# Decoder layer on eight cores: every transfer listed in the order table, bulk loads in steps 0 to 6, projection weights in two halves

**Profiler page.** How to read it: one execution, slowest core, us unless ns; L and a number is a source line. 1 busy time by engine, 2 the same in 40 slices (tenths; PEclk the granted TensorE clock), 3 DMA queues, 4 the chain that set the end, 5 groups by cost and what they waited for, 6 DMA issues and landing times.

```text
span 350.6 us, 8486 instructions; the slowest of 8 cores (341.6 to 350.6 us)
## 1 busy us (share of the span) xinstructions
PE 322.0 (92%) x2852; PEld 291.6 (83%) x2852; DVE 236.9 (68%) x978; ACT 201.1 (57%) x690; POOL 123.0 (35%) x136
## 2 busy tenths in 40 slices
PE   1599699999999999999989999999899997979994
PEld 1488589999888898899978999989798986969993
DVE  0667558756866597648856776776767869674775
ACT  0767358846686278556636796286559744671110
POOL 2025242321433235243222335443415535245232
PEclk9999989999999999999999999999999999889999
DMA  6968864756301034142100142132000000000001
GB/s 178 304 196 234 257 179 153 241 130 183 117 3 63 21 102 152 60 122 90 63 3 0 60 124 66 56 120 93 2 2 1 2 3 31 2 0 2 1 2 60
DMA packets 20055, 30.45 MB, mean 87 GB/s; under 512 B 2230, under 2 KB 9910, under 8 KB 20014
## 3 DMA queue, kind: packets, MB, share of 16 engines
q1 hardware_dynamic: 20014, 29.93, 27.9%
HBM read 19.96 MB, written 9.96 MB: 85 GB/s over the span
## 4 chain that ended last, share of the span: by engine, by line
PE 67%; DVE 8%; issue 6%; DMA 6%; ACT 4%; POOL 4%; SPq 2%; POOLq 0%; DVEq 0%; ACTq 0%
PE ps_f L565 9%; PE ps_f L566 8%; PE ps_f L567 8%; PE ps_t L795 8%; PE ps_s L780 7%; PE ps_mo L635 6%; PE ps_mo L621 5%; PE ps_av L818 4%; PE ps_av L824 3%; DMA at<-in_wq 3%; POOL prob L1353 2%; ACT prob L930 2%; PE ps_f L676 2%; PE ps_s L621 2%; DMA bias<-bias_scratch 1%
## 5 line engine op out<-in xcount | busy, mean ns | idle before, releaser
L930 ACT ACTIVATE prob<-prob,low 128x128 f32<-128x128 f32 x256 | 100.3, 393 | 70.0 <-DVE low L1243 69.4
L1353 POOL TENSOR_TENSOR prob<-prob,inv 128x512 f32<-128x512 f32 x64 | 68.0, 1063 | 142.5 <-DVE inv L1252 142.5
L1266 DVE COPY prob_t<-ps_t 128x512 f32<-128x512 f32 x64 | 44.0, 687 | 19.2 <-PE ps_t L795 17.2
L930 ACT ACTIVATION_READ_ACCUMULATOR prob<-prob,low 128x1 f32 x256 | 48.3, 189 | 0.0
L795 PE MATMUL ps_t<-const,prob 128*128 128x128 f32 x256 | 41.7, 287 | 3.8 <-POOL prob L1353 3.1
L1243 DVE CUSTOM_DVE_ANT_0 prob<-ps_s,bias 128x128 f32<-128x128 f32 x128 | 29.3, 285 | 13.9 <-PE ps_s L780 9.7
L795 PEld LDWEIGHTS ps_t<-const,prob 128*128 128x128 f32 x256 | 28.6, 143 | 11.2 <-POOL prob L1353 7.0
L1243 DVE CUSTOM_DVE_ANT_0 prob<-ps_s,const 128x128 f32<-128x128 f32 x128 | 29.5, 286 | 9.0 <-PE ps_s L780 8.8
L635 PE MATMUL ps_mo<-wp_s,at 128*128 128x256 f32 x128 | 29.3, 381 | 0.7 <-ACT at L947 0.7
L635 PEld LDWEIGHTS ps_mo<-wp_s,at 128*128 128x128 f32 x128 | 23.7, 190 | 4.1 <-ACT at L947 0.9
L1060 DVE TENSOR_TENSOR c_s<-const,ps_f 128x512 f32<-128x512 f32 x32 | 21.6, 677 | 5.8 <-PE ps_f L676 4.9
(11 more groups left out here) (192 smaller groups left out, 898.8 us busy)
## 6 DMA issues: line engine op xcount, KB each, us to landing
bias_scratch<-c_s SPq DMA_DIRECT2D x32, 256.0 KB, 2.4
bias<-bias_scratch SPq DMA_DIRECT2D x32, 256.0 KB, 3.2
raw<-in_x_t SPq DMA_DIRECT2D x4, 256.0 KB, 3.1
at<-in_wv SPq DMA_DIRECT2D x2, 512.0 KB, 5.5
wp_s<-in_wproj SPq DMA_DIRECT2D x1, 1024.0 KB, 8.5
raw<-in_ctx_t SPq DMA_DIRECT2D x4, 256.0 KB, 3.1
xn<-in_x SPq DMA_DIRECT2D x4, 256.0 KB, 3.1
x<-in_wfc_t SPq DMA_DIRECT2D x4, 256.0 KB, 3.5
```

The costliest lines, as they stand in the source:

```text
L930: nc.scalar.activation(p[:, h * T:(h + 1) * T], p[:, h * T:(h + 1) * T], ACT.Exp, bias=low[k % 2][:, h:h + 1], scale=-1.0, accum_out=total ...
L1266: nc.vector.tensor_copy(prob_t[k % 2][:, :], TP[:, :]).then_inc(prob_out[kind], 1)
L1353: nc.gpsimd.tensor_tensor(p, p, inv[k % 2][:, :].unsqueeze(2).to_broadcast([P, 4, T]), ALU.mult).then_inc(normed[kind], 1)
```

**Old kernel.**

| | before |
|---|---|
| time, median of 3 runs | 353.46 us (352.44 to 353.81) |
| profiled execution: its time, and span of its slowest core (3) | 352.43 us, 350.6 us |
| spans of the 8 cores | 345.2, 347.4, 342.4, 350.6, 341.6, 347.5, 344.9, 345.8 us |
| granted TensorE clock, cores 3 and 4 | 0.984, 0.998 |
| TensorE, VectorE, ScalarE, GpSimd busy | 92%, 68%, 57%, 35% |
| DMA | 30.45 MB, 87 GB/s over the span |

**Task.**

```python
Q, K, V = heads(X @ Wq + bq), heads(X @ Wk), heads(X @ Wv)        # 16 heads of 64
R = (X @ Wr + br).reshape(b, t, h, nb)                            # nb = 10
D_ntT = where(valid, b_nd[:, clip(d, 0, maxlen - 1)], 0.0)        # d = t - p, valid: d >= 0
extra = einsum('bhtn,ntp->bhtp', R, D_ntT)
logits = einsum('bhtd,bhpd->bhtp', Q, K) / sqrt(dq) + bias + extra
A = einsum('bhtp,bhpd->bhtd', softmax(logits), V) @ Wproj + bproj
x = layernorm(x + A)
x = layernorm(x + cross_attention(x, ctx))
x = layernorm(x + experts(x))
```

**Patch.** Every transfer becomes an item of the table: `TX/n` loads raw input n, `TW/n` stage weight n, `TC/n` a constant (0 `br`, 1 `b_diag`, 2 `consts`, 3 `bq`, 4 `bproj`, 5 `xwo_t`, 6 and 7 the halves of `wproj`, 8 the padding of the scratch), `BW` and `BR` write and read the bias. The order stays what it was except for the bulk behind step -2: `TW/7` and `TW/8` stay there, `bproj` goes to step 0, the halves of `wproj` to the ends of steps 1 and 3, `xwo_t` to step 6. TensorE waits for both halves before the first self-attention output projection, in step 9. Items of the other engines are not moved. The diff, cut to steps up to 6 (from step 7 on only `BW`, `BR`, `TX`, `TW` are written in where their transfers were issued before):

```diff
@@ -50,58 +50,67 @@
 STEPS = {
-    -7: ("XS@0 RS/0@0 R/0@0 SPLIT/0@0 SPLIT/1@0 CONST/0@0 LW/5@0 CONST/1@0 SPLIT/2@0 R/1@0", "", ""),
-    -6: ("Q/0@0 RS/1@0 C/0@0", "RS/2@0 LW/6@0", ""),
-    -4: ("C/1@0", "C/2@0 SPLIT/4@0", "Q/1@0 R/3@0"),
-    -3: ("K/0@0", "LX@0 C/3@0", "SPLIT/5@0 K/1@0"),
-    -2: ("", "C/4@0", "SPLIT/6@0"),
-    -1: ("", "SCORE Q/2@0 K/2@0", ""),
-    0: ("V/0@0", "XS@1 RS/3@0 C/5@0", "Q/3@0"),
-    1: ("SCORE C/6@0 R/0@1", "R/1@1 RS/0@1", ""),
-    2: ("V/1@0 C/7@0 K/3@0 WEIGH", "", "LDX@0"),
-    3: ("SCORE SPLIT/7@0 SPLIT/8@0 C/0@1", "C/1@1 V/2@0", ""),
-    4: ("RS/1@1 Q/0@1 SPLIT/9@0", "R/2@1 RS/2@1 K/0@1 WEIGH", "SPLIT/10@0"),
-    5: ("", "C/2@1 SCORE CS@0 Q/1@1", ""),
-    6: ("SPLIT/11@0 SPLIT/12@0", "V/3@0 C/3@1 WEIGH", ""),
-...
+    -7: (
+        "TX/0@0 TW/0@0 TC/0@0 TC/2@0 TC/1@0 TW/1@0 TW/2@0 TC/3@0 TW/3@0 TW/4@0 TC/8@0 XS@0 RS/0@0 R/0@0 "
+        "SPLIT/0@0 SPLIT/1@0 CONST/0@0 TW/5@0 CONST/1@0 SPLIT/2@0 R/1@0",
+        "",
+        "",
+    ),
+    -6: ("Q/0@0 RS/1@0 C/0@0 BW/0@0", "RS/2@0 TW/6@0", ""),
+    -4: ("C/1@0 BW/1@0", "C/2@0 BW/2@0 SPLIT/4@0", "Q/1@0 R/3@0"),
+    -3: ("BR/0@0 K/0@0", "TX/1@0 C/3@0 BW/3@0", "SPLIT/5@0 K/1@0"),
+    -2: ("BR/1@0", "C/4@0 BW/4@0", "SPLIT/6@0 TW/7@0 TW/8@0"),
+    -1: ("BR/2@0", "SCORE Q/2@0 K/2@0", ""),
+    0: ("BR/3@0 V/0@0 TC/4@0", "XS@1 TX/2@0 RS/3@0 C/5@0 BW/5@0", "Q/3@0"),
+    1: ("BR/4@0 SCORE C/6@0 BW/6@0 R/0@1", "R/1@1 RS/0@1", "TC/6@0"),
+    2: ("BR/5@0 V/1@0 C/7@0 BW/7@0 K/3@0 WEIGH", "", "LDX@0"),
+    3: ("BR/6@0 SCORE SPLIT/7@0 TW/9@0 SPLIT/8@0 TW/10@0 C/0@1 BW/0@1", "C/1@1 BW/1@1 V/2@0", "TC/7@0"),
+    4: ("BR/7@0 RS/1@1 Q/0@1 SPLIT/9@0 TW/11@0", "R/2@1 RS/2@1 K/0@1 WEIGH", "SPLIT/10@0 TW/12@0"),
+    5: ("BR/0@1", "C/2@1 BW/2@1 SCORE CS@0 TX/3@0 Q/1@1", ""),
+    6: ("BR/1@1 SPLIT/11@0 TW/13@0 SPLIT/12@0 TW/14@0", "V/3@0 C/3@1 BW/3@1 WEIGH", "TC/5@0"),
+...
@@ -473,45 +482,61 @@
                 src, done = (xt_g[g], ld_xt) if what == "XS" else (ct_g[g], ld_ct)
                 sp.dma_start(raw[:, :].rearrange("p (k n) -> p k n", k=KC), src).then_inc(done, 16)
 
-            load_raw(raw_users[0])
-            load_w(0)
-            sp.dma_start(br_s[0:R3, :], br[:, :]).then_inc(ld_br, 16)
-            sp.dma_start(const[:, :], consts[:, :]).then_inc(ld_const, 16)
-            sp.dma_start(c_s[0][0:R3, :], b_diag[:, :]).then_inc(ld_toep, 16)
-            load_w(1)
-            load_w(2)
-            sp.dma_start(bq_s[:, :], bq[:, :]).then_inc(ld_bq, 16)
-            load_w(3)
-            load_w(4)
-
-            sp.wait_ge(const_pool, 1)
-            sp.dma_start(scratch[:, :].rearrange("k (t w) -> t k w", w=ROW)[:, :, 4 * T:ROW],
-                         prob_t[1][:, 0:T].unsqueeze(1).to_broadcast([P, 8, T])).then_inc(pad_w, 16)
+            def bias_read(it):
+                _, m, g = it
+                sp.wait_ge(bias_w[m], 16 * (g + 1))
+                passed(sp, sp_passed)
+                need(sp, masked["A"], 4 * (8 * g + m - 3) + 4)
+                if g == 0 and m == 0:
+                    sp.wait_ge(pad_w, 16)
+                sp.dma_start(bias[(8 * g + m) % 3][:, :],
+                             scratch[m, T - 1:T - 1 + T * (ROW - 1)].rearrange("(t w) -> t w", w=ROW - 1)[:, 0:4 * T]
+                             ).then_inc(bias_r[m], 16)
+
+            def bias_write(it):
+                _, n, g = it
+                sp.wait_ge(ev["C"], 8 * g + n + 1)
+                passed(sp, sp_passed)
+                need(sp, bias_r[n], 16 * g)
+                sp.dma_start(scratch[n, :].rearrange("(t w) -> t w", w=ROW)[:, 0:4 * T], c_s[n % 2][:, :]).then_inc(bias_w[n], 16)
+
+            def load_const(n):
+                if n == 0:
+                    sp.dma_start(br_s[0:R3, :], br[:, :]).then_inc(ld_br, 16)
+                elif n == 1:
+                    sp.dma_start(c_s[0][0:R3, :], b_diag[:, :]).then_inc(ld_toep, 16)
+                elif n == 2:
+                    sp.dma_start(const[:, :], consts[:, :]).then_inc(ld_const, 16)
+                elif n == 3:
+                    sp.dma_start(bq_s[:, :], bq[:, :]).then_inc(ld_bq, 16)
+                elif n == 4:
+                    sp.dma_start(bproj_s[:, :], bproj.rearrange("(a n) -> a n", a=1).to_broadcast([P, E])).then_inc(ld_bproj, 16)
+                elif n == 5:
+                    sp.dma_start(wo_s[:, :].rearrange("p (c n) -> p c n", n=E),
+                                 xwo_t.rearrange("(c p) n -> p c n", p=P)).then_inc(ld_wo, 16)
+                elif n == 8:
+                    sp.wait_ge(const_pool, 1)
+                    sp.dma_start(scratch[:, :].rearrange("k (t w) -> t k w", w=ROW)[:, :, 4 * T:ROW],
+                                 prob_t[1][:, 0:T].unsqueeze(1).to_broadcast([P, 8, T])).then_inc(pad_w, 16)
+                else:
+                    h = HD // P // 2
+                    c = (n - 6) * h
+                    sp.dma_start(wp_s[:, c * E:(c + h) * E].rearrange("p (c n) -> p c n", n=E),
+                                 wproj.rearrange("(c p) n -> p c n", p=P)[:, c:c + h, :]).then_inc(ld_wp, 16)
 
             for t in range(FIRST, END):
-                ahead = slot(t + 3)
-                if ahead and ahead[0] == "A":
-
-                    _, g, m = ahead
-                    sp.wait_ge(bias_w[m], 16 * (g + 1))
-                    passed(sp, sp_passed)
-                    need(sp, masked["A"], 4 * (8 * g + m - 3) + 4)
-                    if g == 0 and m == 0:
-                        sp.wait_ge(pad_w, 16)
-                    sp.dma_start(bias[(8 * g + m) % 3][:, :],
-                                 scratch[m, T - 1:T - 1 + T * (ROW - 1)].rearrange("(t w) -> t w", w=ROW - 1)[:, 0:4 * T]
-                                 ).then_inc(bias_r[m], 16)
                 for it in [it for part in table.get(t, ([], [], [])) for it in part]:
                     what, n, g = it
-                    if what in ("XS", "CS") and raw_users[0] != it != raw_users[-1]:
-                        load_raw(raw_users[raw_users.index(it) + 1])
-                    elif what == "C":
-
-                        sp.wait_ge(ev["C"], 8 * g + n + 1)
-                        passed(sp, sp_passed)
-                        need(sp, bias_r[n], 16 * g)
-                        sp.dma_start(scratch[n, :].rearrange("(t w) -> t w", w=ROW)[:, 0:4 * T],
-                                     c_s[n % 2][:, :]).then_inc(bias_w[n], 16)
+                    if what == "TX":
+                        load_raw(raw_users[n])
+                    elif what == "TW":
+                        load_w(n)
+                    elif what == "TC":
+                        load_const(n)
+                    elif what == "BW":
+                        bias_write(it)
+                    elif what == "BR":
+                        bias_read(it)
                     elif what == "LDX":
                         back = before(xn_users, it)
                         if back:
@@ -526,21 +551,6 @@
                         sp.wait_ge(ln_done[2], g + n + 1)
                         sp.dma_start(out_g[g][:, ss[0]:ss[-1] + 1, :],
                                      x3_of(g)[:, ss[0] * E:(ss[-1] + 1) * E].rearrange("p (s e) -> p s e", e=E)).then_inc(st_out, 16)
-                    elif what == "SPLIT" and EARLY <= n < NW - 2:
-                        load_w(n + 2)
-                    elif what == "LW":
-                        load_w(n)
-                    elif what == "LX":
-                        load_raw(raw_users[1])
-                if t == -2:
-
-                    sp.dma_start(wp_s[:, :].rearrange("p (c n) -> p c n", n=E),
-                                 wproj.rearrange("(c p) n -> p c n", p=P)).then_inc(ld_wp, 16)
-                    sp.dma_start(wo_s[:, :].rearrange("p (c n) -> p c n", n=E),
-                                 xwo_t.rearrange("(c p) n -> p c n", p=P)).then_inc(ld_wo, 16)
-                    sp.dma_start(bproj_s[:, :], bproj.rearrange("(a n) -> a n", a=1).to_broadcast([P, E])).then_inc(ld_bproj, 16)
-                    load_w(EARLY)
-                    load_w(EARLY + 1)
             sp.wait_ge(st_out, 16 * (NG + 1))
 
 
@@ -630,7 +640,7 @@
                     if n == 0:
                         free_mob(it)
                         if g == 0:
-                            te.wait_ge(ld_wp, 16)
+                            te.wait_ge(ld_wp, 32)
                     for c in range(8):
                         last = nc.tensor.matmul(MOB[:, n * E:(n + 1) * E], at[:, c * N2 + n * T:c * N2 + (n + 1) * T],
                                                 wp_s[:, c * E:(c + 1) * E], start=c == 0, stop=c == 7)
```

More of the change, by code:

```diff
@@ L52 @@
 STEPS = {
[19 rows of a table removed]
-    12: ("", "WEIGH", ""),
+    -7: (
[4 more added lines that the diff above has]
+    ),
[19 rows of a table added]
     13: ("R/0@2 SCORE X1L@0", "", ""),
     14: ("", "QX@0 WEIGH RS/0@2", ""),
-    15: ("V/3@1 SCORE", "", "R/1@2 C/0@2"),
[1 row of a table added]
     16: ("VX@0", "RS/1@2 WEIGH", ""),
```

(19 more changed lines are left out.)

**Forecast.** TensorE was taken to bound the kernel, busy 92% of the span. A 3.3 us gap plus 1.7 us of clock gave at most 5.0 us; less about 1 us, about 3.9 us, so 349.5 us, range 346.0 to 353.8 us.

**After the run.** The edit saved 1.5% of the run time.

| | before | after |
|---|---|---|
| time, median (4 runs each) | 353.63 us | 347.84 us (346.86 to 348.89) |
| ratio | | 0.9846, 95% interval 0.9815 to 0.9877 |
| profiled execution: time, span of its slowest core | 352.43 us, 350.6 us (core 3) | 348.56 us, 346.6 us (core 2) |
| spans of the 8 cores: lowest, mean, highest | 341.6, 345.7, 350.6 us | 339.9, 343.4, 346.6 us |

A forecast was written before the change was run, and what follows sets the result against it.

The forecast's parts named there:

- its gap at 42 us: TensorE on core 3 stands still for 3.28 us around 42 us, because a bias read issued behind five bulk loads lands late.
- the 8.9 us: Landing time of one bias read; counted from about 33 us it gives 41.9 us, when VectorE's masking starts again.
- full score banks: During the 3.28 us gap the score banks stay full, and TensorE's filler work hangs on items behind the masking.
- The clock behind the gap is 0.66 and costs 1.7 us: In the 5 us after TensorE's gap the granted clock is 0.66 instead of 1.00, costing 1.7 us of work.
- About 1 us of the gain is taken off: Off the 5.0 us: two weight loads still precede the read, the queue stays full, or another core becomes slowest.
- the issue time removed at 2 us: The change takes about 2 us of SyncE issue, with 1.4 MB, out of the queue ahead of the bias reads.
- the 5.0 us that I had called the most: Upper limit of the gain on core 3, the slowest: 3.3 us of gap plus 1.7 us of clock.
- my other reason: Another core with a smaller gap may become the slowest; part of the grounds for taking off about 1 us.
- What is saved passes to the end: TensorE has no such gap from 45 us on, so time saved at 42 us should reach the kernel's end.
- A half of wproj delays the read behind it as the whole did: In step 1 or 3: TensorE idle again about 3.3 us, clock 0.66 behind it, first gap only halved.
- the way to the other side: Strongest slower case, a wproj half delaying a read: about 356 us; slower by over 0.5% had chance 0.11.

**Why the prediction was right in its way and range, and too small in its size.**

The main cause is measured. Before the change five bulk loads stood ahead of the read of the bias for slot 2. The read landed 13.5 us behind the last bias write, up to about 10 us nothing waits for it, and TensorE stood still for 3.1 us in the mean of the cores (1.4 to 4.6), with a lower clock behind it on five of them. After the change the read landed at 6.8 us and no core waited for it.

With wproj alone put back the read landed at 11.6 us and the wait was 1.2 us; with bproj and xwo_t alone put back it landed at 9.4 us, and the wait was 0.2 us, all of it on one core; with these two and only the first eighth of wproj (128 KB) put back it landed at 11.7 us, and the wait was 1.5 us. So bproj and xwo_t cost next to nothing by themselves, and a small third load beside them is enough to make TensorE wait. The times of these three kernels (350.10, 346.55 and 348.92 us) don't tell them from the changed one, as their intervals overlap with its own: the traces show the cause, and the times only its sum. No run put all three back in full.

Point by point:

- *TensorE bounds the kernel, and its gap at 42 us comes from a late read of the bias.* Right. On core 3 TensorE was busy for 1.72 us of the 5 from 40 us on before and for 5.00 us after. Two details were off: the 8.9 us were those of the read behind it (the read for slot 2 took 8.8 us and landed at 41.7 us), and full score banks are not what the trace names. TensorE waited for a bank that ScalarE frees, whose copy stood behind the exponentials, which waited for the masking (3.86 us).
- *The clock behind the gap is 0.66 and costs 1.7 us.* Right in size. On the five cores where it fell, the stretch from the first Q product to the output projection took 61.6 us, on the three others 58.4. That is 3.2 us more, of which 1.7 us is longer waiting (3.7 against 2.0 us) and 1.5 us is left for the clock. By the Trainium skill, page "TensorE: Matmul & The Clock Gate", section "HAM oscillation — how this bites in real kernels", waits for a transfer are one way into such a fall. The traces agree that it follows the wait (0.77 between 42 and 49 us behind the gap of core 3, 1.00 there after the change).
- *About 1 us of the gain is taken off, because the two weight loads still stand ahead of the read and the queue stays full.* This is the step that failed, a term of the sum that should have been near nothing. The two loads still stand there and the DMA of core 3 is still busy for 0.67 to 0.87 of the time from 28 to 50 us, but no core waited for the read. I had priced every delay of the read as a delay of the kernel. There were 3.2 us to spare between the 6.8 us at which it now lands and the 10 us at which waiting starts; I had also put the issue time removed at 2 us, and it was 3.8 (5.5 to 1.7 us, means of the cores), as the two weight loads that stay were issued faster too. On the five cores where the clock had fallen the stretch went from 61.6 us to the 56.7 us that is now the mean of all cores: 4.9 us, the 5.0 us that I had called the most, and not 3.9. The slowest core had been one of those five. (In the mean of all eight the stretch got shorter by 3.7 us only.) That another core might become the slowest, my other reason, did happen: it is core 2 after the change, one of the two with a new wait.
- *What is saved passes to the end.* Right: from the first output projection to the end the cores took 272.5 us before and 273.2 us after, so 0.7 us of it may have been given back, and nothing was added to it. The rest of the 5.8 us, 0.9 us beside the 4.9, is inside the interval of 4.3 to 6.5 us and is put down to nothing. Each kernel has one traced execution, and that of the kernel before was a short one: its cores took 345.7 us in the mean, where executions of the same kernel beside the two groups of experiments took 347.4 and 348.7 us.
- *A half of wproj delays the read behind it as the whole did.* That was the way to the other side, and a small part of it happened: two cores waited for 1.3 to 1.4 us for a late write of the bias at about 48 us, with the clock kept. With wproj whole in step 1 that wait was 1.2 us in the mean and up to 3.0 us, and the clock of that core fell to 0.79. With the 1.4 MB in one block right behind the two reads the stretch took 58.4 us: 1.7 us of the 3.7 us gained were lost again (time 350.70 us, with an interval that overlaps with that of the change). On the two cores that waited, the half had taken over 9 us to land, and at most 7.6 us on the others. With bproj alone put back one core had the same again (9.0 us for the half, 7.8 us for the write behind it, a wait of 1.5 us), so bproj in step 0 is not needed for it. No run took the half away alone, and in the kernel with bproj and xwo_t put back, which has the same halves, no core waited for that write.

**What to carry to other kernels.**

Before a bulk load is moved in a queue, find for each small transfer behind it how late it may land without anyone waiting, and price only what lies beyond that; loads that cost little ahead of it one by one can be dear together (0.2 us of waiting for the two small ones, 1.2 us for the large one, 3.1 us for all three). Load what is needed late in pieces, each behind a transfer that someone waits for soon: the place took away one gap, and the pieces kept the next one small (0.3 us instead of 1.2 us). A gap on TensorE is dearer than its length when the granted clock falls behind it, and on eight cores it is the worst core that counts.

**What the runs showed of the hardware.**

What a transfer ahead in SyncE's queue cost the read behind it did not go by its bytes alone: 1.4 us for 128 KB (bproj), 2.6 us for 384 KB in two transfers, 4.9 us for 512 KB in three, 4.8 us for 1 MB in one, 6.7 us for 1.4 MB in three. About 1 us for each transfer and 3.6 us for each MB gives 1.5, 3.4, 4.8, 4.6 and 8.0 us, an estimate that fits all but the last within 0.8 us. The Trainium skill, page "DMA: Bandwidth & Descriptors", section "Anatomy of one DMA — SWDGE (gpsimd) path", prices a single transfer issued from GpSimd in the same form, a fixed 2 us and the bytes. The share for each transfer is smaller here, where SyncE issued and the transfers overlapped. The same page, section "Queues, rings and completion order", says that each DMA engine takes one issuer's descriptors in ring order. The traces agree: on core 3 before the change the five loads and the read behind them landed in the order of their issue (36.5 to 41.7 us), and the read took 8.0 us from issue to landing behind 1.4 MB of bulk and 5.1 us without it, in the means of the cores.

The issue itself gets slow when much stands ahead: on core 3 SyncE took 1.68 us to issue `xwq_t` behind four bulk loads before the change, and 0.49 us behind one after it. From the last bias write to the read it took 5.5 us with five loads between, 3.6 us with the same five but only an eighth of wproj, and 1.7 us with two, in the means of the cores.

The clock did not follow the length of the gap alone. Before the change it fell on the cores with 3.1 to 4.6 us of waiting and held on those with 1.4 to 2.8 us. With bproj, xwo_t and only an eighth of wproj put back one core held it behind 3.1 us, and another lost it (0.76 between 42 and 49 us) behind 2.3 us; with the 1.4 MB in one block behind the reads a core lost it behind 2.4 us (0.66 between 50 and 55 us).
